# Retention, router and shared expert: the second half of the choice, the slots and the expert search in one step per shared turn, and shared products and counts in retention's drain

**Profile.** The page is one execution under the profiler, slowest core; times in us unless marked ns, Lnnn a source line. Parts: engine busy times, 40 slices in busy tenths (PEclk is TensorE's granted clock), DMA queues, the critical chain, the costliest instruction groups (busy, mean ns, idle before and its releaser), DMA issues. The chain is left out here.

```text
span 1021.4 us, 28611 instructions
## 1 busy us (share of the span) xinstructions
PE 913.6 (89%) x10122; PEld 687.7 (67%) x10122; DVE 716.1 (70%) x1564; ACT 638.3 (62%) x1306; POOL 609.7 (60%) x1278
## 2 busy tenths in 40 slices
PE   6999999788989999269999999999999999935776
PEld 5888888677989999145666666666666666524654
DVE  4888898567545444366888888888888888727652
ACT  4777776331224444227888888888888888743552
POOL 4777776566737767554666676766666665334003
PEclk9999999899999999559999999999999999976989
DMA  8200000412123332153353434453444434102000
GB/s 321 116 3 2 3 2 2 135 40 86 51 67 96 96 93 74 56 165 117 118 158 117 140 121 153 132 159 117 137 124 128 137 117 131 42 21 64 4 2 21
DMA packets 68571, 93.71 MB, mean 92 GB/s; under 512 B 11474, under 2 KB 60242, under 8 KB 63954
## 3 DMA queue, kind: packets, MB, share of 16 engines
q1 hardware_dynamic: 63186, 80.76, 25.6%
q0 software_dynamic: 5248, 11.15, 3.1%
HBM read 57.60 MB, written 33.23 MB: 89 GB/s over the span
## 5 line engine op out<-in xcount | busy, mean ns | idle before, releaser
L1461 DVE TENSOR_REDUCE a_neg_max<-a_slot 128x4 f32<-128x1024 f32 x256 | 306.0, 1218 | 79.3 <-PE a_slot L1598 62.1
L1550 ACT ACTIVATE a_pT<-a_slot 128x1024 f32<-128x1024 f32 x256 | 255.5, 1026 | 8.6 <-PE a_slot L1598 5.1
L1631 PE MATMUL a_ps_o<-a_pT,a_v_pad 128*32 128x256 f32 x2048 | 137.9, 387 | 0.0
L1598 PE MATMUL a_slot<-a_k_stack,a_q_stack 62*128 62x256 f32 x1024 | 120.9, 317 | 5.7 <-DMA a_q_stack<-q_dram 3.8
L1598 PE MATMUL a_slot<-a_q_stack,a_k_stack 64*128 64x256 f32 x1024 | 114.6, 312 | 3.6 <-ACT a_pT L1550 1.9
L1598 PEld LDWEIGHTS a_slot<-a_k_stack,a_q_stack 62*128 62x128 f32 x1024 | 79.7, 192 | 48.1 <-issue 22.2
L517 POOL DMA_INDIRECT y_rows<-h,m_token x80 | 81.1, 1014 | 47.0 <-issue 33.0
L1598 PEld LDWEIGHTS a_slot<-a_q_stack,a_k_stack 64*128 64x128 f32 x1024 | 75.5, 187 | 34.8 <-issue 23.4
L560 DVE TENSOR_TENSOR r_score<-banks,r_decay 128x512 f32<-128x512 f32 x128 | 81.3, 677 | 7.0 <-PE banks L917 7.0
L1631 PEld LDWEIGHTS a_ps_o<-a_pT,a_v_pad 128*32 128x32 f32 x2048 | 53.6, 109 | 45.7 <-issue 19.4
L500 POOL DMA_INDIRECT sorted_in<-h,m_slot x64 | 65.3, 1020 | 30.0 <-issue 17.0
(11 more groups left out here) (291 smaller groups left out, 2038.0 us busy)
## 6 DMA issues: line engine op xcount, KB each, us to landing
a_k_stack<-k_dram SPq DMA_DIRECT2D x64, 256.0 KB, 3.0
a_q_stack<-q_dram SPq DMA_DIRECT2D x64, 256.0 KB, 3.6
k_dram<-a_part SPq DMA_DIRECT2D x64, 128.0 KB, 2.3
q_dram<-a_part SPq DMA_DIRECT2D x32, 256.0 KB, 2.1
h<-sorted_in SPq DMA_DIRECT2D x80, 66.0 KB, 2.0
expert_up<-in_eu_dram SPq DMA_DIRECT2D x1, 4096.0 KB, 22.7
out_dram<-e_x_plus_h SPq DMA_DIRECT2D x32, 128.0 KB, 2.1
h<-y_rows SPq DMA_DIRECT2D x7, 512.0 KB, 4.3
```

What stands on the lines that cost most here:

```text
L1461: nc.vector.tensor_reduce(neg_max[:, p, half, t, :, g], slots[SLOT_OF["m", j]][:].rearrange("p (c r) s -> p c r s", c=TILES), AX.X, ALU.ma ...
L1550: nc.scalar.activation(pT[:, j % PT_RING], slots[SLOT_OF["e", j]][:], ACT.Exp).then_inc(e_read, 1)
L1598: ins = nc.tensor.matmul(slot[:, tile * UT + r], weights[at, n, half, g * UT + r, of_weights].bitcast(F32R), moving[at, n, half, g * UT + ...
L1631: ins = nc.tensor.matmul(ps_o[q * APAD:(q + 1) * APAD, g // 2], v_pad[:, p, t, g * UNIT + q], pT[:, (2 * g + t) % PT_RING, q], start=g % 2 ...
```

**Old kernel.**

| what | value |
| --- | --- |
| median of three runs | 1022.21 us (1020.53 to 1022.84) |
| the profiled execution | 1023.18 us, its span 1021.4 us |
| busy of the span: TensorE (PE) | 913.6 us, 89% |
| VectorE (DVE) / ScalarE (ACT) / GpSimd (POOL) | 716.1 / 638.3 / 609.7 us |
| mean granted TensorE clock | 0.946 of full speed |
| shared products (`up`), first to last matmul start | 185.8 to 286.1 us |
| scatters, first to last start | 191.6 to 286.0 us |

**Reference program.**

```python
x = x + retention(layernorm(x)) @ Wo                 # 8 heads, decaying scores plus a carried state
h = layernorm(x)
logits = h @ w_router.T                              # 16 experts, top 1
scores = sigmoid(logits) * one_hot(argmax(logits))
expert_out = sum_e ((up_e * silu(gate_e)) @ down_e)  # of the token's one expert, on h * score
shared = (silu(h @ w_gate.T) * (h @ w_up.T)) @ w_down.T
x = x + shared + expert_out
# then: softmax attention over 16 heads, and a block on the 63 chosen tokens of 4 sequences
```

**Change tried.** The last four iterations of lag 3 and above change on every engine. TensorE takes the first half's counts and `up(0)` at iteration 34, behind the transposes of its list, and further `up` and `down` in the iterations behind it, six turns instead of five in all. ScalarE copies the counts and runs the first six gates between the drain's steps, with the SiLU table asked for earlier. VectorE scales the first four sequences' rows in iterations 30 and 31, and makes `span(0)`, `slots(0)` and `gated(0)` in iteration 35, the first two ahead of the last residual. GpSimd scatters two tiles ahead of the last `inv_std2` and three behind it. In the shared turns, rows are scaled two sequences per turn in turns 2 and 3 and one per turn behind that, without the pause at sequence 16; the second half's choice takes turns 7 to 11, one step each, its counts come before `up(13)`, `span(1)` is in turn 13, the slots in three parts in turns 14 to 16 (two parts in turns 8 and 9 before), `count_tiles` in turn 17, and the eight steps of `find_experts` and its end in turns 18 to 26 (11 and 12 before).

```diff
@@ -36,14 +36,14 @@
 ROUTED = P // RPAD
 PART_TILES = NT // 2
 REGION = (NT + 1) * P
-SLOT_STARTS = (0, 8, PART_TILES, PART_TILES + 8)
+SLOT_STARTS = (0, 8, PART_TILES, PART_TILES + 8, PART_TILES + 20)
 PREPARE = 12
 CHOOSE = 25
 FIRST_SCALED = 4
-LATE_CHOICE = 6
-DRAIN_ROWS = 3
-DRAIN_GATES = 4
-DRAIN_SHARED = 5
+LATE_CHOICE = 7
+DRAIN_ROWS = 5
+DRAIN_GATES = 6
+DRAIN_SHARED = 6
 W = D + 4
 
 
@@ -500,13 +500,15 @@
                 nc.gpsimd.indirect_dma_start(sorted_in, bass.IndirectOffsetOnAxis(ap=slot[:, t:t + 1], axis=0),
                                              h2_all[:, t, :], None).then_inc(scattered, 16)
 
-            def scatter_first(s, p, r):
-                if isinstance(s, int) and s == B - 1:
-                    for t in range(DRAIN_ROWS):
-                        scatter(t)
-
-            pipeline(pool, [(keep_h2, 6), (inv_std2, 5), (decay_q, 3), (inv_std1, 0), (prepare, 0), (scatter_first, 5), (keep_h2T, 5)],
-                     B, B)
+            def scatter_first(rows):
+                def step(s, p, r):
+                    if s == B - 1:
+                        for t in rows:
+                            scatter(t)
+                return step
+
+            pipeline(pool, [(scatter_first(range(0, 2)), 5), (inv_std2, 5), (scatter_first(range(2, DRAIN_ROWS)), 6), (keep_h2T, 6),
+                            (keep_h2, 6), (decay_q, 3), (inv_std1, 0), (prepare, 0)], B, B)
             for t in range(DRAIN_ROWS, NT):
                 scatter(t)
             for t in range(NX // PAIR):
@@ -618,10 +620,6 @@
                 nc.vector.tensor_tensor(some, some, row_score[:, s * TPS:(s + 1) * TPS].unsqueeze(2)
                                         .to_broadcast([P, TPS, D]), ALU.mult).then_inc(scaled, 1)
 
-            D_ = [(decay_scores(tile), 3) for tile in range(RT)]
-            pipeline(dve, [(stats1_of, 0), (settle2, 5), (decayed_k, 3), (moments2, 5), D_[0], D_[1], (settle1, 0), D_[2],
-                           (mask_state, 3), (moments1, 0), D_[3], (residual, 4), (stats2_of, 4), (choose_first, 0)], B, B)
-
             def span(half):
                 dve.wait_ge(tables, 5)
                 if half:
@@ -656,19 +654,6 @@
                 chained(nc.vector.tensor_tensor_scan(end[:], ones[:], tiles[:], 0.0, ALU.mult, ALU.add))
                 chained(nc.vector.tensor_scalar(skipped[:], tiles[:], -float(P), float(REGION), ALU.mult, ALU.add))
 
-            def find_experts(half):
-                some = slice(half * NX // 2, (half + 1) * NX // 2)
-                over_tiles = lambda a: a[0:1].unsqueeze(1).to_broadcast([1, NX // 2, NE])
-                reached = work[0:1, 0:NX // 2]
-                chained(nc.vector.tensor_tensor(reached, tile_no[:, some].unsqueeze(2).to_broadcast([1, NX // 2, NE]),
-                                                over_tiles(end), ALU.is_ge))
-                chained(nc.vector.tensor_reduce(expert_f[:, some], reached, AX.X, ALU.add))
-                chained(nc.vector.tensor_tensor(reached, reached, over_tiles(skipped), ALU.mult))
-                chained(nc.vector.tensor_reduce(row_f[:, some], reached, AX.X, ALU.add))
-                if half:
-                    chained(nc.vector.scalar_tensor_tensor(row_i[:], tile_no[:], float(P), row_f[:], ALU.mult, ALU.add))
-                    nc.vector.tensor_scalar(expert_i[:], expert_f[:], float(NE - 1), None, ALU.min).then_inc(expert_done, 1)
-
             def gated(s):
                 after(dve, gate_done, s + 1)
                 after(dve, down_done, s - 1)
@@ -681,40 +666,71 @@
                 nc.vector.tensor_tensor(some, some, bank[4 + s % 2][:, 0:S].rearrange("p (t d) -> p t d", t=TPS),
                                         ALU.add).then_inc(shared_added, 1)
 
-            dve.wait_ge(row_score_done, 1)
-            for s in range(FIRST_SCALED):
-                scale_rows(s)
-            span(0)
-            slots(0)
-            gated(0)
+            def find_experts(n):
+                half, op = divmod(n, 4)
+                some = slice(half * NX // 2, (half + 1) * NX // 2)
+                over_tiles = lambda a: a[0:1].unsqueeze(1).to_broadcast([1, NX // 2, NE])
+                reached = work[0:1, 0:NX // 2]
+                if op == 0:
+                    chained(nc.vector.tensor_tensor(reached, tile_no[:, some].unsqueeze(2).to_broadcast([1, NX // 2, NE]),
+                                                    over_tiles(end), ALU.is_ge))
+                elif op == 1:
+                    chained(nc.vector.tensor_reduce(expert_f[:, some], reached, AX.X, ALU.add))
+                elif op == 2:
+                    chained(nc.vector.tensor_tensor(reached, reached, over_tiles(skipped), ALU.mult))
+                elif op == 3:
+                    chained(nc.vector.tensor_reduce(row_f[:, some], reached, AX.X, ALU.add))
+
+            def number_experts():
+                chained(nc.vector.scalar_tensor_tensor(row_i[:], tile_no[:], float(P), row_f[:], ALU.mult, ALU.add))
+                nc.vector.tensor_scalar(expert_i[:], expert_f[:], float(NE - 1), None, ALU.min).then_inc(expert_done, 1)
+
+            def scale_first(s, p, r):
+                if CHOOSE + 5 <= s < CHOOSE + 5 + FIRST_SCALED // 2:
+                    n = 2 * (s - CHOOSE - 5)
+                    if n == 0:
+                        dve.wait_ge(row_score_done, 1)
+                    scale_rows(n)
+                    scale_rows(n + 1)
+
+            def place_first(s, p, r):
+                if s == B - 1:
+                    span(0)
+                    slots(0)
+
+            def gate_first(s, p, r):
+                if s == B - 1:
+                    gated(0)
+
+            D_ = [(decay_scores(tile), 3) for tile in range(RT)]
+            pipeline(dve, [(stats1_of, 0), (settle2, 5), (decayed_k, 3), (moments2, 5), D_[0], D_[1], (settle1, 0), D_[2],
+                           (mask_state, 3), (moments1, 0), D_[3], (place_first, 4), (residual, 4), (stats2_of, 4), (choose_first, 0),
+                           (scale_first, 0), (gate_first, 4)], B, B)
+
             slots(1)
             gated(1)
             next_scaled = FIRST_SCALED
             for s in range(2, B):
                 gated(s)
                 add_shared(s - 2)
-                if next_scaled < (B if s > LATE_CHOICE + 1 else PART_TILES // TPS):
-                    if next_scaled == PART_TILES // TPS:
-                        dve.wait_ge(row_score_done, 2)
-                    scale_rows(next_scaled)
-                    next_scaled += 1
-                if s == LATE_CHOICE - 1:
-                    for n in range(2):
-                        choose(1, n)
-                elif s == LATE_CHOICE:
-                    for n in range(2, 5):
-                        choose(1, n)
-                elif s == LATE_CHOICE + 2:
+                for n in range(2 if s < 4 else 1):
+                    if next_scaled < B:
+                        if next_scaled == PART_TILES // TPS:
+                            dve.wait_ge(row_score_done, 2)
+                        scale_rows(next_scaled)
+                        next_scaled += 1
+                if s in range(LATE_CHOICE, LATE_CHOICE + 5):
+                    choose(1, s - LATE_CHOICE)
+                elif s == LATE_CHOICE + 6:
                     span(1)
-                    slots(2)
-                elif s == LATE_CHOICE + 3:
-                    slots(3)
-                elif s == LATE_CHOICE + 4:
+                elif s in range(LATE_CHOICE + 7, LATE_CHOICE + 10):
+                    slots(s - LATE_CHOICE - 5)
+                elif s == LATE_CHOICE + 10:
                     count_tiles()
-                elif s in (LATE_CHOICE + 5, LATE_CHOICE + 6):
-                    find_experts(s - LATE_CHOICE - 5)
-            for s in range(next_scaled, B):
-                scale_rows(s)
+                elif s in range(LATE_CHOICE + 11, LATE_CHOICE + 19):
+                    find_experts(s - LATE_CHOICE - 11)
+                elif s == LATE_CHOICE + 19:
+                    number_experts()
             for s in range(B - 2, B):
                 add_shared(s)
 
@@ -839,20 +855,27 @@
             def counts_first(s, p, r):
                 if s == B - 1:
                     copy_counts(0)
+
+            def silu_first(s, p, r):
+                if s == B - 1:
                     nc.scalar.preload_act_table(ACT.Silu)
 
-            def gates_first(s, p, r):
-                if s >= B - DRAIN_GATES:
-                    gate_of(s - B + DRAIN_GATES)
-
-            pipeline(act, [(copy_qk, 3), (copy_v, 3), (copy_hT, 2), (copy_h2T, 6), (norm1, 1), (keep_logits, 8), (copy_logits, 7), (copy_oT, 4),
-                           (norm2, 5), (score_first, 0), (counts_first, 4), (gates_first, 4 + DRAIN_GATES)], B, B)
+            def gates_first(turns):
+                def step(s, p, r):
+                    if s == B - 1:
+                        for n in turns:
+                            gate_of(n)
```

(31 more changed lines are left out.)

**Effect.** Faster: a run takes 1.5% less time than it did.

The changed kernel took 1006.35 us, the median of four runs (1005.70 to 1006.88), against 1022.02 us for the kernel before (1020.53 to 1022.84). The ratio is 0.9852, 95% interval 0.9836 to 0.9867: 15.7 us less. The profiled execution took 1006.85 us, its span is 1005.1 us.

A forecast was written before the change was run, and what follows sets the result against it. The prediction took GpSimd's scatters to set the stage's end, with TensorE almost as late. Scatter waits of 13.0 us plus 3 us from the drain, less about 1.5 us, gave 14.5 us off: 1007.7 us, between 1004 and 1014 us.

The forecast's parts named there:

- GpSimd's scatters set the end of the stage: Stage up to the first sorted rows on TensorE (291.51 us): TensorE nearly as late, its gain slightly larger, so GpSimd ends it.
- The 13.0 us of scatter waits go almost whole: Shared turns: VectorE's side work, dealt one step per turn, fits beside the products, removing almost all 13.0 us.
- The drain is worth about 3 us: Retention's drain: first slots some 5 us earlier, but the last inverse deviation stands between scatters; about 3 us stays.
- feared ring of short waits in the drain: Retention's last sequence and normalization: in-order streams wait for one another, second choice late, about 1024 us; slower given 0.02.
- TensorE gets work in its gap of 4.10 us, keeps its clock and no longer waits for the choice; its gain is the larger one: TensorE around the last normalization and late choice: 4.10 us gap filled, 3.66 us wait gone, gain a little above GpSimd's.
- VectorE's waits for late rows come from its own bursts: Shared turns: VectorE stalls behind the second half's choice, slots and expert search, so scatters wait 13.0 us for scaled rows.
- The 1.5 us deducted for waits that the new order leaves or makes: Whole stage: about 1.5 us taken off the 16 us sum for remaining or new waits, leaving 14.5 us.
- The stages behind simply start earlier: Experts' stage behind the changed one: TensorE busy throughout, so it should simply start earlier; no further gain named.
- the forecast of 14.5 us: Stage up to the first sorted rows: 13.0 + 3 = 16 us off, less about 1.5 us for waits.

**Why the prediction was right.**

The forecast was 1007.7 us (1004 to 1014) with 0.96 for faster; measured were 1006.35 us. The main cause of the outcome is the new order of the shared expert's turns: VectorE's side work, the choice of the second half above all, no longer stands in a burst in front of the products and the row scaling, TensorE asks for the choice's counts six turns later, and rows are scaled earlier, so that GpSimd issues its 64 scatters almost without a wait for VectorE: these waits fell from 13.0 to 0.3 us, the last scatter ended at 271.94 instead of 286.92 us, and the first sorted rows reached TensorE at 276.66 instead of 291.51 us. With the new order of the turns alone, on the old drain, the kernel took 1010.47 us against 1021.71 us for the kernel before beside it, 11.2 of the 15.7 us. Which of the three changes in the turns gives how much is settled only in part, as told below.

Point by point:

- *GpSimd's scatters set the end of the stage.* Right. With half of `down` left out of the changed kernel, TensorE was done 10.2 us earlier, yet the kernel took 1007.60 us and the first sorted rows came at 277.63 us. From the last scatter's end to the first sorted rows it was 4.59 to 4.81 us in the six kernels where TensorE was done before them. The Trainium skill, "DMA: Bandwidth & Descriptors", section on the anatomy of one DMA, says that a transfer issued from GpSimd costs a fixed 2.0 us or so, most of it until the write is confirmed; the traces agree with the size, with a median of 2.4 us from a scatter's issue to its landing in the kernel before and 2.3 us in the one with the new turns alone, the data's own time included. How much of it is the confirmation no run here shows.
- *The 13.0 us of scatter waits go almost whole.* Right in the trace, 12.7 us. With the new turns on the old drain 1.2 us were left, 11.8 less, and the time fell by 11.2 us.
- *The drain is worth about 3 us.* Right in size: the new drain with the old turns took 1018.45 us, 3.3 us less than before, and without the new drain the changed kernel is 1010.47 - 1006.35 = 4.1 us slower. GpSimd's first scatter starts 5.1 us earlier, and with the last inverse deviation between scatters it has two tiles of lead left at 196 us, 2.5 us at 1.27 us each. The feared ring of short waits in the drain, which would have ended at about 1024 us, did not form.
- *TensorE gets work in its gap of 4.10 us, keeps its clock and no longer waits for the choice; its gain is the larger one.* Right: its last shared product ends 17.3 us earlier (289.74 to 272.43), GpSimd's last scatter 15.0 us. Of TensorE's gain, 14.85 us count; the rest became its wait of 4.23 us for the sorted rows, where it had waited 1.77.
- *VectorE's waits for late rows come from its own bursts.* Right, but only half the mechanism, since the prediction took VectorE's and TensorE's waits as two separate losses. TensorE's wait for the choice's counts, and the lower clock behind it, also delay the turns that VectorE's slots and rows are tied to. With only the late choice put back into a burst, and its counts right behind it as before, the kernel took 1012.83 us, 6.5 us above the changed kernel: 4.38 us of wait, 1.7 us more on the next eight products, and, 22 us later, a scatter that waited 4.71 us for its slots. Whether the burst or the early place of the counts costs more was not tested. With only the slots and the search put back into bursts the kernel took 1008.85 us, 2.5 us above with overlapping intervals, and the end moved over to TensorE (279.46 us). So the choice with its counts is the larger part. With all bursts put back and only the early row scaling and the new drain kept it took 1015.20 us: the lead in rows brings GpSimd's last scatter to 276.45 us and leaves TensorE behind, at 284.51 us.
- *The 1.5 us deducted for waits that the new order leaves or makes.* A guess that no row bore out beforehand. GpSimd's last scatter ends 14.98 us earlier, 1.0 us short of the 13.0 + 3 us: 12.7 us come from the waits and 2.3 are left for the drain. That the sum came out near is in part luck. One new wait is in the traces, ahead of the first scatter. The SiLU table is asked for in retention's iteration 33, in front of the last sequence's copies of q and k:

```profile
174.20 1.28 ACT L861 ACT_TABLE_LOAD   x1
175.49 0.37 ACT L796 COPY r_kT<-banks 128x256 f32<-128x256 f32 x1
```

```profile
176.71 1.15 PE L940 MATMUL banks<-r_qT,r_kT 32*128 32x256 f32 x16 [1.16 <-ACT r_kT L796]
```

  The first fence is ScalarE's timeline in the changed kernel, the second TensorE's: the load of 1.28 us turns into 1.16 us of wait for the last scores. Neither kernel with the old drain has a wait there, and all six with the new one have it. Whether moving the load would give the 1.16 us back was not tried. Nor was the load free before the change, where it stood in the chain of the 4.10 us gap:

```profile
186.42 1.28 ACT L842 ACT_TABLE_LOAD   x1
187.72 0.37 ACT L804 COPY r_h2T<-banks 128x256 f32<-128x256 f32 x1
188.15 0.90 POOL L464 COPY h2T<-r_h2T 128x256 f32<-128x256 f32 x1 [4.04 <-ACT r_h2T L804]
190.66 0.19 POOL L445 TENSOR_TENSOR r_shift<-r_minus_mean,r_rstd 128x2 f32<-128x2 f32 x1
```

  On ScalarE the load stood in front of the last sequence's `r_h2T` copy; GpSimd waited 4.04 us for that copy and only then made the last normalization's `r_shift`, for which TensorE's 4.10 us gap waited in turn. The Trainium skill, "ScalarE: Activation LUTs", section "What ACT_TABLE_LOAD costs", gives 1283 ns for the load and another 1380 ns of drain for each switch. The trace agrees with the first figure, and does not show the second: the next copy starts 1.29 us after the load does.
- *The stages behind simply start earlier.* Nearly: the traces are 14.85 us apart at the first sorted rows, 15.25 at the end of the routed experts, some 0.6 us more at the end of the attention stage and 0.5 more at the end of the span. So the forecast of 14.5 us fits the stage, and most of what the time fell beyond it arose in stages that the prediction put at nothing. What gave it was not isolated, and one profile of each kernel doesn't separate it from the spread of the executions.

**What to carry to other kernels.**

Where one engine feeds two others in turns, compare its side work with its slack in a turn. Here a turn takes 2.62 us and VectorE's product, sum and row scaling 0.69 + 0.41 + 0.42 us of it, which by an estimate leaves 1.1 us: one step of the choice (about 0.7 us) fits, two or three do not. Just as important is where the consumer asks for the result: with the counts right behind the choice TensorE stood still for 4.38 us, then ran eight products in 3.62 instead of 1.89 us, and everything tied to the turns was late. With one step per turn and the counts in front of `up(13)` it did not wait at all. Look for the engine whose instructions run back to back behind the last wait; here 11.8 us fewer waits of GpSimd gave 11.2 us of time. A second engine that is nearly as late must be sped up with it: with the rows scaled early and the bursts kept, TensorE held the end at 284.51 us. When work is moved up into a drain, look at each in-order queue for what it now stands in front of: a table load of 1.28 us stood in front of a copy in the chain of TensorE's 4.10 us gap before the change, and now stands in front of copies that TensorE waits 1.16 us for.

**What the runs showed of the hardware.**

How TensorE's clock answered to waits of 2 to 4 us was not to be forecast from their length alone. In the kernel with the choice in a burst, the windows around the wait show a granted clock that falls in it and stays at half, the 1.2 GHz level, for the products behind it (columns: stretch, busy of TensorE, its weight loads, VectorE, ScalarE, GpSimd, granted clock, DMA share, GB/s):

```profile
200.00:205.00 5.00, 4.93 (x30) 4.28 (x28) 3.21 (x7) 1.89 (x5) 3.78 (x5) 1.00 0.17 55
205.00:209.30 4.30, 0.00 (x0) 0.00 (x0) 4.12 (x8) 2.49 (x3) 3.38 (x4) 0.81 0.13 45
209.30:214.00 4.70, 4.68 (x13) 3.56 (x14) 0.00 (x0) 0.20 (x1) 3.66 (x4) 0.50 0.14 49
214.00:219.00 5.00, 5.00 (x30) 4.64 (x30) 2.55 (x6) 1.47 (x3) 3.83 (x4) 0.95 0.16 54
```

With only the slots and the search in bursts, a wait of 1.79 us left the next eight products at 1.97 us with a granted clock of 1.00, the 2.4 GHz level, and one of 2.19 us that followed 5 us later took them to 2.96 us, with 0.63 granted over the next 2.8 us. In the kernel with the new drain and the old turns a wait of 2.15 us behind the same step, the second part of the search, left the next eight at 1.97 us, with 1.00 granted. So nearly the same wait cost clock in one kernel and none in the other; these runs do not show what decides it.
